# Cross-attention with a neighbour graph: VectorE's first residual ahead of the stacked tail, TensorE's product slices shifted by one tile, and its two table reads parted

### What does this kernel compute?

```python
def xattn(x, ctx, mask, ...):
    Q, K, V = x @ Wq.T + bq, ctx @ Wk.T + bk, ctx @ Wv.T + bv       # heads of 16
    attn = softmax(where(mask != 0, Q @ K.T / 4, -inf))
    y = x + (attn @ V) @ Wo.T + bo
    return layernorm(y) * ln_g + ln_b

def graph(xyz, points, w_center, w_neighbor):                       # xyz = ctx, points = the result above
    d2 = sq[:, :, None] + sq[:, None, :] - 2 * einsum('bdn,bdm->bnm', xyz, xyz)
    idx = top_k(-d2, 8)
    for i in range(4):
        p = leaky_relu(points, 0.01)
        g = group_point(p, idx)
        c = einsum('oi,bin->bon', w_center[i], p)
        gn = einsum('oi,bikn->bokn', w_neighbor[i], g)
        points = (c + gn.sum(axis=2)) / 9 + points
    return points
```

### What was edited?

Three edits. On VectorE `stack_tail(b)` moves from ahead of `graph_lo(b - 1, 0)` to behind it. On TensorE the shares of the ten parts change: the pair (0, 10) goes from part 4 (between `graph_r(0)` and `graph_u(1)`) to part 5 (between `graph_u(1)` and `graph_r(1)`), and the pair (2, 8) from part 8 (between `graph_r(2)` and `graph_u(3)`) to part 7 (between `graph_u(2)` and `graph_r(2)`); the other parts hold what they held. In `finish`, TensorE reads `n` of the next batch ahead of the wait for `rows_hi_ready`, and `before` at the end, where it read both.

```diff
-        SHARES = (40, 8, 6, 4, 12, 8, 14, 8, 12, 8)
+        SHARES = (40, 8, 6, 4, 10, 12, 13, 9, 11, 8)
...
+        def count_of(eng, b):
+            return eng.value_load(table[0:1, bass.ds(b, 1)], min_val=1, max_val=TILES)
+
+        def before_of(eng, b):
+            return eng.value_load(table[0:1, bass.ds(b + B, 1)], min_val=0, max_val=(B - 1) * TILES)
+
         def tiles_of(eng, b):
-
-            n = eng.value_load(table[0:1, bass.ds(b, 1)], min_val=1, max_val=TILES)
-            before = eng.value_load(table[0:1, bass.ds(b + B, 1)], min_val=0, max_val=(B - 1) * TILES)
-            return n, before
+            return count_of(eng, b), before_of(eng, b)
...
                     near_marks(b - 1, KC - 1)
-                    stack_tail(b)
                 for k in range(BLOCKS):
                     if not first:
                         graph_lo(b - 1, k)
                     if k == 0 and not first:
+                        stack_tail(b)
                         query_leads_diag(b)
...
                     pe.wait_ge(near_ready, b * KC + 1)
                     queries(b + 1, range(0, KC - 1))
+                    n = count_of(pe, b + 1)
                 else:
                     pe.wait_ge(pts_ready, b * BLOCKS)
...
-                return None if last_batch else tiles_of(pe, b + 1)
+                return None if last_batch else (n, before_of(pe, b + 1))
```

### What does the profiler show before the change?

How to read it: one execution, slowest core, us unless ns; L and a number is a source line. 1 busy time by engine, 2 the same in 40 slices (tenths; PEclk the granted TensorE clock), 3 DMA queues, 4 the chain that set the end, 5 groups by cost and what they waited for, 6 DMA issues and landing times.

```text
span 567.8 us, 14805 instructions
## 1 busy us (share of the span) xinstructions
PE 515.0 (91%) x5368; PEld 376.4 (66%) x5369; DVE 406.5 (72%) x874; ACT 231.2 (41%) x438; POOL 214.2 (38%) x296
## 2 busy tenths in 40 slices
PE   4698889999999999999999999999999999999856
PEld 1487757657787576675777577757765778667545
DVE  4757766876967665387698769876987697856564
ACT  3345456323654216642174217421742175224521
POOL 6000137704760011870297029712971297001000
PEclk9799989999999999999999999999999999999979
DMA  7940003310421000312030204130303030000000
GB/s 249 344 135 3 1 2 119 88 45 16 128 77 46 0 0 14 108 32 108 0 122 31 109 0 122 29 110 0 122 29 111 0 122 16 1 1 14 1 2 14
DMA packets 18659, 35.08 MB, mean 62 GB/s; under 512 B 1660, under 2 KB 1760, under 8 KB 18636
## 3 DMA queue, kind: packets, MB, share of 16 engines
q1 hardware_dynamic: 18636, 34.78, 19.2%
HBM read 33.14 MB, written 1.64 MB: 61 GB/s over the span
## 4 chain that ended last, share of the span: by engine, by line
PE 59%; DVE 17%; issue 14%; ACT 3%; DMA 3%; POOL 1%; DVEq 1%; SPq 1%; POOLq 0%; ACTq 0%
PE psK L1097 9%; PE psB L1078 8%; PE psS L1097 7%; PE psK L1216 6%; PE psK L1225 4%; PE psA L1066 4%; DVE tile_max L884 3%; PE psS L1358 3%; DVE marked L866 2%; DVE near L856 2%; PE psS L1299 2%; DMA ctx<-in_ctx 2%; PE psS L1246 2%; DVE lre L790 1%; POOL ctx_lo L447 1%
## 5 line engine op out<-in xcount | busy, mean ns | idle before, releaser
L447 POOL TENSOR_TENSOR ctx_lo<-ctx,ctx_hi 128x256 f16<-128x256 f32 x168 | 120.3, 752 | 10.9 <-DVE ctx_hi L714 10.9
L503 POOL TENSOR_TENSOR diag<-strip,ident_half 128x128 f32<-128x128 f32 x32 | 20.2, 634 | 177.9 <-ACT strip L567 177.9
L575 ACT ACTIVATE u_hi<-psA 128x400 f16<-128x400 f32 x28 | 14.1, 504 | 108.8 <-PE psA L1066 108.8
L1097 PE MATMUL psK<-ctx_hi 128*128 128x256 f16 (+1 forms) x165 | 53.2, 323 | 0.1
L1097 PE MATMUL psK<-ctx_hi,ctx_lo 128*128 128x256 f16 (+1 forms) x165 | 53.1, 322 | 0.0
L1097 PE MATMUL psK<-ctx_lo,ctx_hi 128*128 128x256 f16 (+1 forms) x165 | 53.1, 322 | 0.0
L884 DVE TENSOR_REDUCE tile_max<-psS 100x4 f32<-100x512 f32 x48 | 30.9, 686 | 24.9 <-PE psS L1246 24.5
L797 DVE TENSOR_TENSOR u_lo<-psA,u_hi 128x400 f16<-128x400 f32 x28 | 16.0, 572 | 40.9 <-ACT u_hi L575 40.9
L1097 PE MATMUL psS<-ctx_hi 128*128 128x128 f16 (+1 forms) x176 | 44.2, 273 | 0.0
L1097 PE MATMUL psS<-ctx_hi,ctx_lo 128*128 128x128 f16 (+1 forms) x176 | 44.2, 272 | 0.0
L1097 PE MATMUL psS<-ctx_lo,ctx_hi 128*128 128x128 f16 (+1 forms) x176 | 44.1, 272 | 0.0
(11 more groups left out here) (288 smaller groups left out, 1336.2 us busy)
## 6 DMA issues: line engine op xcount, KB each, us to landing
ctx<-in_ctx SPq DMA_DIRECT2D x23, 768.0 KB, 4.8
ctx<-in_ctx SPq DMA_DIRECT2D x7, 512.0 KB
xq<-in_x SPq DMA_DIRECT2D x8, 200.0 KB
xr<-in_x SPq DMA_DIRECT2D x8, 200.0 KB
out<-pts SPq DMA_DIRECT2D x8, 200.0 KB
ctx<-in_ctx SPq DMA_DIRECT2D x21, 72.0 KB
k_stash<-in_L_xattn_Wq SPq DMA_DIRECT2D x1, 1024.0 KB, 9.2
k_stash<-in_L_xattn_Wk SPq DMA_DIRECT2D x1, 1024.0 KB, 11.5
```

What stands on the lines that cost most here:

```text
L447: piece = pool.tensor_tensor(ctx_lo[0:rows, i + t, cols], landing(c, o)[0:rows, t, cols], ctx_hi[0:rows, i + t, cols], ALU.subtract)
L503: pool.tensor_tensor(diag[:, i * P:i * P + P], strips[i][:, 0:P], ident_half[:], ALU.mult).then_inc(diag_ready, 1)
L1097: last = nc.tensor.matmul(strip_banks[k % 2][:, 0:D - k * P], left[:, c, k * P:k * P + P], right[:, c, k * P:D], start=i + j == 0, stop=False)
```

### What were the times without the change?

| | |
|---|---|
| measured runs | 571.38, 571.24, 570.27 us; median 571.24 |
| the profiled execution's own time | 569.54 us, span 567.8 us |
| TensorE matmul busy | 515.0 us (91%) |
| VectorE busy | 406.5 us (72%) |
| ScalarE, GpSimd busy | 231.2 us (41%), 214.2 us (38%) |
| chain that ended last | PE 59%, DVE 17%, issue 14%, ACT 3%, DMA 3% |
| mean granted TensorE clock | 0.985 |

### What was expected?

In the changed stretch TensorE alternates strip products with graph steps, and VectorE's converts wait for the last strip. The shifted slices' 1.4 us and the read's 0.5 us sum to 1.9 us: 569.3 us, range 567.5 to 571.2.

### Did it help?

Faster: a run takes 1.5% less time than it did.

The changed kernel takes 561.89 us (median of four, 560.10 to 563.63) where the kernel before takes 570.75 us (568.63 to 571.38): ratio 0.9849, 95% interval 0.9816 to 0.9883, so 6.7 to 10.5 us faster. Forecast were 569.3 us and a range of 567.5 to 571.2: the direction was right, the size was four to five times too small.

What follows compares the result with a forecast made beforehand.

Steps and rivals of the forecast that it cites:

- The moved stacked tail buys nothing: VectorE, ahead of u_lo: the first graph product waits for ScalarE's adjT, so moving the stacked tail gains nothing by itself.
- The shifted slices: TensorE's moved tiles (0, 10) and (2, 8) among the graph steps: 0.2 us a batch kept in seven batches, 1.4 us.
- One table read takes about 0.35 us: TensorE's gap of 0.99 us before a batch's first matmul: one of two reads, about 0.35 us, moves under a wait.
- Only two of seven batches keep what the read gives: The gain of the moved table read ahead of the next graph: two of seven batches may keep it, 0.5 us.
- GpSimd absorbs an earlier TensorE: Ahead of the next graph, GpSimd's chain starts from the layer norm and holds VectorE's lre; an earlier TensorE mostly waits.
- The way to the slower side: Read of n delays transposes more than the wait hides, fourth graph_u gives back the second's gain: 572.6 us; slower 0.09.

### Why was the prediction wrong?

The main cause: the kernel became faster because one of TensorE's two table reads left the gap ahead of a batch's first transpose. With the reads parted alone the kernel took 563.53 us against 569.72, 6.2 us (3.7 to 8.2 by the interval) of the 8.9. That read acts in two ways that need each other in the batches whose attention has one tile, five of the seven that count. It lets TensorE start 0.77 us sooner (gap of 0.99 us down to 0.22), and this lead is enough for VectorE to get its small row_max in ahead of GpSimd's addition xr, so that its next instruction, the first lre, stands behind xr and no longer behind the following one, GpSimd's difference xq; lre then ends 1.14 us sooner, and the first graph_r starts 1.05 us sooner.

Point by point:

- **The moved stacked tail buys nothing: right.** The first graph product still waits 0.56 us for ScalarE's adjT. The new shares without the moved tail gave a period of 56.69 us, with it 56.65, and both gain the same 1.6 us behind the first graph_r over the seven periods.
- **The shifted slices give 0.4 us at the second graph step, lose most of it at the third and fourth, 0.2 us a batch and 1.4 us in sum: right.** Measured were 0.24 us in a one-tile batch of the changed kernel and 1.6 us over seven periods. The second graph_u came 0.50 us sooner behind the first graph_r, the second graph_r kept 0.43 of it, the third graph_r gave back 0.28, and the fourth graph_u took back 0.13. In the time of the whole kernel it is at the edge of what can be seen: 568.30 us against 569.92 with the shares, 569.83 against 569.72 with shares and tail.
- **One table read takes about 0.35 us: wrong, and this is the first step that failed.** It was guessed as a share of the 0.99 us gap. The reads are instructions of TensorE's sequencer, and the lines of that queue show them. Count, minimum, median, maximum ns and start of the load and of the check that ends each read, kernel before, one batch; first the read of n, then of before:

```profile
L311 PEldq TENSOR_LOAD <-table x1: 303/303/303, 353.7 to 353.7; - x1
L311 PEldq SEQ_ASSERT  x1: 18/18/18, 354.3 to 354.3; - x1
```
```profile
L312 PEldq TENSOR_LOAD <-table x1: 303/303/303, 354.4 to 354.4; - x1
L312 PEldq SEQ_ASSERT  x1: 18/18/18, 355.1 to 355.1; - x1
```

The load takes 0.30 us, but a whole read, with the address ahead of it and the two steps behind, is 0.8 us from check to check. The reads begin about 1.1 us before the array has worked off its last products (353.6 against 354.7), and the first transpose starts 0.64 us after the last check. So one read is nearly hidden, and with one read left the gap is 0.22 us; the second lengthened the gap by its whole length. A third, unused read given to the kernel before lengthened it by another 0.65 us, to 1.64. Parting the reads therefore did not save a third of the gap but most of it, 0.77 us. The Trainium skill, "DMA: Bandwidth & Descriptors", section "Latency and other measured facts", gives about 600 ns as the least of a `tensor_load`; this trace has 303 ns for the instruction itself and 0.8 us for all that a read takes, so the measurement decides.
- **Only two of seven batches keep what the read gives: 0.5 us. Too small, mostly by the size of the read.** Two batches at 0.35 us would have been 0.7 us even by the prediction's own numbers. With the reads parted alone the two batches with more tiles kept 1.5 us.
- **In the batches with one tile GpSimd absorbs an earlier TensorE: wrong in its conclusion, and this cost the most.** It was put at nothing for five batches; with the reads parted alone they gave 5.0 us. The observations under it were right: lre was stretched from 0.69 to 1.69 us by GpSimd's xq (a subtraction, not an addition), and xr did start 27.1 us after neg_maxT in both kernels, whatever TensorE did. When the kernel before was given a wait that kept xq behind lre, lre took 0.68 us. What failed was to treat the hold as a wall. It goes by whole instructions: who comes first goes first. VectorE came 0.45 us after xr had begun; 0.78 us sooner it comes ahead of it and moves up one place, which is worth more than the lead. When the changed kernel was made to keep lre behind xq, with the gap still at 0.20 us, it took 567.43 us where it had taken 561.89 (the kernel before took 569.72 and 570.75 us in these two series): there the absorption that was forecast does occur. That the lead was larger than the distance was not aimed at by the change; it is how the two engines happened to stand. With a lead of 0.35 us row_max would have come at 27.2 us after neg_maxT, where xr starts at 27.1; that the batch would then have gained nothing was not run. But the last period shows both sides of that edge for row_max, first in the changed kernel, then with the reads parted alone:

```profile
475.73 1.27 POOL L498 TENSOR_TENSOR xr<-xr,bo_rows 100x512 f32<-100x512 f32 x1
475.80 1.25 DVE L899 TENSOR_TENSOR row_max<-row_max,tile_max 100x32 f32<-100x32 f32 x1
```
```profile
474.84 0.19 DVE L899 TENSOR_TENSOR row_max<-row_max,tile_max 100x32 f32<-100x32 f32 x1
474.93 1.28 POOL L498 TENSOR_TENSOR xr<-xr,bo_rows 100x512 f32<-100x512 f32 x1
```

Arriving 0.07 us after xr, row_max took 1.25 us; arriving 0.09 us ahead of it, 0.19 us. The Trainium skill, "SBUF — State Buffer", section "SBUF: two separate sides", says that the port pair which the two engines share is an exclusive lock for the length of an instruction, against a VectorE instruction with two inputs in SBUF when GpSimd's reads SBUF too; the trace agrees, with lre and row_max, which have two such inputs, ending only after the whole GpSimd instruction, and xq growing from 1.17 to 2.21 us once VectorE was ahead.
- **Why not all of the 1.14 us arrives.** TensorE waited only about 0.25 us for adj: in the kernel before its transposes of adj start 0.41 us after the last strip product, in the changed kernel 0.17 us.

```profile
373.23 0.33 PE L1097 MATMUL psS<-ctx_hi,ctx_lo 128*128 128x384 f16 x1
373.64 0.40 PE L1057 MATMUL psB<-ident,adj 128*128 128x128 f16 x4
```
```profile
369.49 0.33 PE L1100 MATMUL psS<-ctx_hi,ctx_lo 128*128 128x384 f16 x1
369.66 0.39 PE L1060 MATMUL psB<-ident,adj 128*128 128x128 f16 x4
```

With xq kept behind lre in the kernel before, lre ended 1.04 us sooner but the first graph_r only 0.28. With the read, TensorE itself arrives 0.77 us sooner, and the two sum to the 1.05 measured. Each alone is worth little: VectorE's place alone took the kernel from 569.72 to 567.96 us, and TensorE's earlier start with lre kept behind xq gave nothing in a one-tile batch (56.82 us, against 56.65 for shares and tail alone).
- **The way to the slower side, that the moved read delays the transposes behind it: did not occur.** The last product of `finish` ends 14.0 us after neg_maxT in both kernels.

The sum over the seven periods then reads: ahead of the first graph_r the parted reads alone gain 6.5 us, behind it the shares gain 1.6 us; the changed kernel has 6.9 and 1.6. The first of these periods begins at half clock, for 2.6 to 4.0 us by the trace; without this period the changed kernel gains 7.1 us, the reads alone 6.0, shares and tail 1.8.

### What carries over to other kernels?

Cost a register read by the sequencer's own lines and by what the engine still has queued: of two reads in a row the first can be nearly free and the second be exposed in full. Where an engine is stretched by another that holds a port which both use, look at the order of arrival, not only at the hold: a lead slightly larger than the distance to the next long instruction of the other engine gains a whole instruction, a smaller one may gain nothing (row_max took 0.19 us when it came 0.09 us ahead of GpSimd's xr, and 1.25 us when it came 0.07 us behind). And before putting a gain to the end, ask how long the consumer waits for it; two small leads on two engines can be worth much more together than one by one.

### What did the runs show of the hardware that was not expected?

- With a third table read, a gap of 1.64 us on TensorE, where it had been 0.99, was followed in three of seven batches by a granted clock at half (1.2 GHz of 2.4) for 3.4 us, 0.50 in the window from 303 to 305 us, and such a batch with one tile took 1.4 us more (58.70 us against 57.31). In the other four batches of the same run the same gap was not followed by it, and with the gap of 0.99 us no batch between 80 and 514 us had it (granted clock 1.00).
- Up to 80 us and from 530 us on, all eight traces have stretches with the granted clock at half, and they differ from trace to trace: the first neg_maxT comes between 73.4 and 76.7 us, which is as much as the shares and the tail are worth together. The latest two, at 76.6 and 76.7, are the two kernels that have both the new shares and the moved tail; whether that is chance is not shown. Executions of one kernel differ in the mean clock as well: in 24 of the kernel before it was 0.979 (median 570.75 us) to 0.988 (568.27 us). Changes of this size are read better from the periods than from the whole time.
